# Products that nobody reads, issued in four waits of TensorE

## The diff under test

A helper issues `count` matmuls of 128x128 by 128x512 on the first part of `wMX`, each beginning anew in the same accumulator, with no semaphore raised. It is called with 20, 17, 12 and 9 products, 58 in all. Two waits are added, so that `wMX` is there to be read (`m_mx` 2) and so that VectorE has read the last scores out of `ps_P` (`m_ma` 4).

```diff
+        def pe_unread(pe, out, count):
+            for i in range(count):
+                pe.matmul(out, wMX[:, 128 * (i % 4):128 * (i % 4) + 128], wMX[:, 0:512],
+                          start=True, stop=True, skip_group_check=True)
+
         def pe_ffn_part(pe, g, h, kbs, first, final):
...
             pe.wait_ge(m_vt, 6)
             pe.wait_ge(m_dsm, 16)
+            pe.wait_ge(m_mx, 2)
+            pe_unread(pe, ps_D[0][:, :], 20)
             for g, h in ((0, 0), (0, 1), (1, 0)):
                 pe.wait_ge(m_t[1, g], 16)
                 pe.wait_ge(m_mx, 6)
...
                 if P:
                     pe_state(pe, a)
                 else:
+                    pe_unread(pe, ps_P[:, 0:512], 17)
                     pe.wait_ge(m_qw, 2)
                 pe_query(pe, P, 0)
                 pe_query(pe, P, 1)
+                if P == 1:
+                    pe.wait_ge(m_ma, 4)
+                    pe_unread(pe, ps_P[:, 0:512], 12)
                 pe_state(pe, b)
                 if P == 0:
+                    pe_unread(pe, ps_P[:, 0:512], 9)
                     pe.wait_ge(m_qw, 4)
                 pe_query(pe, P, 2)
```

## What the kernel has to compute

```python
def attn(hidden, wq):                        # 16 heads of 64, no softmax
    q = (hidden @ wq).reshape(B, N, H, hd).transpose(0, 2, 1, 3)
    xh = hidden.reshape(B, N, H, hd)         # keys and values are the input itself
    pre = jnp.tril(jnp.einsum('bhnd,bhdm->bhnm', q, xh.transpose(0, 2, 3, 1)))
    return jnp.einsum('bhnm,bhmd->bhnd', pre, xh.transpose(0, 2, 1, 3))

def ffn(x, wr, wi, bias):                    # a sparse matrix between two FFTs
    y = jnp.einsum('bnd,do->bno', jnp.fft.fft(x), jax.lax.complex(wr, wi))
    return jnp.real(jnp.fft.ifft(y)) + bias

x = x + 0.5 * ffn(layernorm(x), ...)         # x: 8 x 4096 x 1024, float32
x = x + attn(layernorm(x), wq)
x = x + 0.5 * ffn(layernorm(x), ...)
```

## Baseline

| | |
|---|---|
| time before, median of 3 runs | 954.35 us (953.81 to 954.9) |
| profiled execution, its own time | 954.7 us |
| its span on the slowest core (core 5) | 953.3 us |
| spans of cores 0 to 7 | 951.4, 952.9, 951.1, 952.6, 951.7, 953.3, 934.0, 935.1 us |
| mean granted clock of cores 0 to 7 | 0.954, 0.951, 0.951, 0.952, 0.953, 0.949, 0.980, 0.980 |
| TensorE matmul busy (core 5) | 890.5 us, 93% |
| VectorE busy | 754.1 us, 79% |
| ScalarE busy | 349.9 us, 37% |
| GpSimd busy | 279.3 us, 29% |

### Its profile

How to read it: one execution, slowest core, us unless ns; L and a number is a source line. 1 busy time by engine, 2 the same in 40 slices (tenths; PEclk the granted TensorE clock), 3 DMA queues, 4 the chain that set the end, 5 groups by cost and what they waited for, 6 DMA issues and landing times.

```text
span 953.3 us, 21294 instructions; the slowest of 8 cores (934.0 to 953.3 us)
## 1 busy us (share of the span) xinstructions
PE 890.5 (93%) x7892; PEld 566.6 (59%) x7892; DVE 754.1 (79%) x985; ACT 349.9 (37%) x411; POOL 279.3 (29%) x326
## 2 busy tenths in 40 slices
PE   0789779899999999999999999999999999999887
PEld 0567336565664757575757575666666665657653
DVE  4878778978586787979797969697979787858783
ACT  3656536252332334342424243433333333313220
POOL 0224422051231324142423232323323232302121
PEclk9989798878888999999999999999999999999999
DMA  8864636342434738373737464555454545232432
GB/s 257 272 171 105 170 67 139 85 89 45 106 73 89 134 67 156 67 155 46 166 57 138 86 136 84 126 88 123 90 121 97 117 91 125 53 89 46 116 62 89
DMA packets 213942, 104.74 MB, mean 110 GB/s; under 512 B 201169, under 2 KB 201297, under 8 KB 212817
## 3 DMA queue, kind: packets, MB, share of 16 engines
q1 hardware_dynamic: 213840, 103.37, 49.4%
q10 hardware_dynamic: 2, 0.02, 0.0%
HBM read 36.26 MB, written 16.78 MB: 56 GB/s over the span
## 4 chain that ended last, share of the span: by engine, by line
PE 77%; DVE 9%; issue 5%; DMA 3%; ACT 3%; POOL 2%; DVEq 0%; ACTq 0%; SPq 0%; POOLq 0%
PE ps_D L493 42%; PE ps_D L520 22%; PE ps_P L537 4%; PE ps_O L581 3%; PE ps_O L570 3%; PE ps_S L552 2%; DMA wst<-wf 2%; PE ps_D L503 1%; DVE bnst L964 1%; PE ps_all L605 1%; PE ps_all L607 1%; DVE R L995 1%; DMA R<-x 1%; DVE fold L1045 1%; ACT nb L729 1%
## 5 line engine op out<-in xcount | busy, mean ns | idle before, releaser
L493 PE MATMUL ps_D<-wMX,pT 128*128 128x512 f16 x1000 | 245.8, 390 | 3.0 <-DMA pT<-tk 2.1
L493 PE MATMUL ps_D<-wMY,pT 128*128 128x512 f16 x1000 | 244.2, 388 | 0.0
L400 POOL TENSOR_TENSOR R<-R,sbias 128x1024 f32<-128x1024 f32 x64 | 156.5, 2447 | 279.7 <-DVE sp L1019 135.7
L493 PEld LDWEIGHTS ps_D<-wMY,pT 128*128 128x128 f16 x1000 | 99.7, 100 | 124.2 <-issue 25.5
L493 PEld LDWEIGHTS ps_D<-wMX,pT 128*128 128x128 f16 x1000 | 93.5, 100 | 114.1 <-issue 25.7
L520 PE MATMUL ps_D<-qT,wQX 128*128 128x256 f16 x1024 | 139.4, 281 | 11.4 <-ACT wQX L846 6.6
L520 PE MATMUL ps_D<-qT,wQY 128*128 128x256 f16 x1024 | 138.8, 281 | 0.0
L964 DVE BATCH_NORM_STATS2 bnst<-R 128x6 f32<-128x512 f32 x192 | 123.9, 679 | 3.6 <-DMA R<-x 0.5
L995 DVE SCALAR_TENSOR_TENSOR R<-ps_D,scal,R 128x512 f32<-128x512 f32 x128 | 94.8, 741 | 36.9 <-PE ps_D L493 34.1
L761 ACT ACTIVATE sp<-sc 128x1024 f16<-128x1024 f32 x64 | 67.7, 1057 | 147.0 <-DVE sc L1011 147.0
L988 DVE SCALAR_TENSOR_TENSOR tk<-tk,nb 128x1024 f16<-128x1024 f16 x64 | 80.0, 1250 | 49.0 <-ACT tk L744 49.0
(11 more groups left out here) (87 smaller groups left out, 897.2 us busy)
## 6 DMA issues: line engine op xcount, KB each, us to landing
R<-x SPq DMA_DIRECT2D x32, 512.0 KB, 6.5
out<-R SPq DMA_DIRECT2D x31, 512.0 KB, 2.9
wst<-wf SPq DMA_DIRECT2D x8, 1024.0 KB, 20.4
wqA<-wq SPq DMA_DIRECT2D x12, 512.0 KB, 8.1
tst<-tab SPq DMA_DIRECT2D x2, 1024.0 KB, 17.8
wqB<-wq SPq DMA_DIRECT2D x4, 512.0 KB, 6.3
pT<-tk SPq DMA_TRANSPOSE x64, 4.4
sbias<-bias SPq DMA_DIRECT2D x1, 512.0 KB, 14.7
```

Of the source, the lines that this page charges most:

```text
L400: gp.tensor_tensor(r[:, :], r[:, :], sbias[:, :], op=ALU.add).then_inc(m_b[k], 1)
L493: last = pe.matmul(out[:, :], t[:, 1024 * v + 128 * kb:1024 * v + 128 * kb + 128], w[:, 1024 * kb + 512 * h:1024 * kb + 512 * (h + 1)], st ...
```

## Forecast, written ahead of the run

It took TensorE, almost never idle from the second pair to the tail, as the bound, so earlier gains reach the end: 954.35 - 2.5 - 0.5 = 951.3 us, range 932 to 956.

## Measured

New time over old: 0.9825, so faster.

The changed kernel takes 937.85 us (median; 936.94 to 938.16 in three of its four timed runs) against 954.08 us for the kernel before: a ratio of 0.9825, with an interval of 0.9806 to 0.9845. In the fourth run, of 973.11 us, all four cores of one die had a lower mean clock, 0.92 to 0.95, and it is not compared with the others.

What follows compares the result with a forecast made beforehand.

Steps and rivals of the forecast that it cites:

- its likeliest case: Whole kernel: the 0.81 clock stays and spared half clock brings 951.3 us; faster at all had a chance of 0.6.
- the case without the stretch: Filled waits keep all cores out of the 0.81 clock of about 154 to 310 us: near 933 us, one chance in five.
- 3.0 us of half clock spared: TensorE's restarts after waits: 2.5 us won after the 7.10 us wait, and 0.5 us net in the second pair.
- I forecast that it stays: Cores 0 to 5, about 154 to 310 us: the granted clock of 0.81 remains despite the filled waits.
- booked the group of 17 at 0: Queries' start at 142.40 us, slow at 1.87 us for eight: any gain only lengthens TensorE's wait for wQX until 154.02.
- 2.5 us behind the preparation: After the 7.10 us wait: two groups of six at half clock lose 2.56 us, nearly all booked as won.
- 0.5 us in the second pair: Second pair: net plus of 0.5 us, some half clock spared against the last group's cost of 0.8 us.
- VectorE waits for those products, so I book nearly all: Products after the 7.10 us wait: of 2.56 us lost at half clock, 2.5 us reach the end.
- charged 0.8 us: Last group, the 12 products: at most 2.9 us in a 2.13 us wait, so up to 0.8 us too long.
- The wait of 2.13 us: TensorE's wait at the last group's place, compared with at most 2.9 us for its 12 products.

## Afterwards

### Why the prediction was right on the direction and wrong on its likeliest case

**The main cause.** What decided the time is not the half clock behind four waits but a third clock, 0.81 of full speed, that most executions of the kernel before had on some pairs of cores from about 152 us on, for some 158 us (the stretch, below). The kernel before lost 16 to 19 us by it: in one execution its cores 0 to 5 took 951.1 to 953.3 us, its cores 6 and 7, without it, 934.0 and 935.1 us. On one chip 24 of 44 pairs of cores had a mean clock under 0.97 with the kernel before and 1 of 24 with the change; with the 17 products ahead of the first queries taken out it was 19 of 32, and the time went back from 937.00 to 954.73 us. So the 17 products, 3.84 us of work that nobody reads, are worth about 17.7 us there, and the other 41 without them nothing that shows (954.73 against 954.59 us for the kernel before).

**The forecast that it gets faster** was right, and the range held the time, for it reached down to the case without the stretch. That case was named, priced at 933 us (now 937.85) from the two cores that had escaped it, and given one chance in five. But the forecast of a gain rested on 3.0 us of half clock spared, with the stretch staying, and its figure of 951.3 us was 13.4 us off. Where the stretch stayed, with the 17 products taken out, there was no gain at all (954.73 against 954.59 us). So the direction was right by luck, through the case that was held less likely.

**The step that failed** is the sentence "I forecast that it stays". The prediction had seen that steady work later ran at 1.00, so that density does not bring the stretch, and that restarts might. It did not follow the cores back to what lies just ahead of 152 us: a wait of 4.24 us, then queries at half clock (1.87 us for eight matmuls, 1.04 at full clock), then the rise to full clock near 146 us. With the 9 products alone in the later wait the trace showed the stretch setting in at 149.7 us, some 4 us behind that rise and while products were running. All eight cores had that wait and that start, the two that stayed out of the stretch as well; so they make it likely and do not bring it each time. This is core 6 of the kernel before, at 1.04 us in place of 1.23 after the later wait:

```profile
141.16 1.87 PE L520 MATMUL ps_D<-qT,wQX 128*128 128x256 f16 x8 [4.25 <-ACT wQX L846]
...
147.35 1.04 PE L520 MATMUL ps_D<-qT,wQX 128*128 128x256 f16 x8
...
157.16 1.04 PE L520 MATMUL ps_D<-qT,wQX 128*128 128x256 f16 x8
```

The prediction booked the group of 17 at 0, since TensorE waits for ScalarE afterwards, and so missed what it does to the clock. For the half clock that the group saves directly, 0 came out right, but by another wait: with the 17 alone the third query started 10.7 us behind the first on every core, where it had been 11.4 to 12.9 us, so part of the gain passed the wait for `wQX`. The first query of the second pair, behind a wait for `qT`, came 46.0 to 46.6 us behind the first of all, against 46.1 to 47.0 us in the kernel before: there the gain was all but gone.

**The direct gain was over-sized**: 2.5 us behind the preparation and 0.5 us in the second pair, 3.0 us in all. Executions without any stretch took 937.5 to 939.4 us with the kernel before (seven, on two chips) and 935.8 to 938.3 us with the change (nine, in two other sets of runs): medians of 938.3 and 937.4, so about 1 us, though not measured side by side on one chip. The step that failed here is "VectorE waits for those products, so I book nearly all". Of 2.56 us of half clock on core 5, 1.49 us came back as a new wait: TensorE now reaches the products with the last parts of the matrix ahead of VectorE, which writes them (`wMY`). Counted from the start of the last product of the preparation, and in the mean of the eight cores, those products started 16.6 us behind it instead of 17.5, and the first queries 42.9 us instead of 43.4: 0.8 and 0.5 us earlier. VectorE had been only just ahead of TensorE all the time, and a wait that had not shown became the limit.

**The 12 products do not overrun.** The prediction charged 0.8 us. They took 2.75 us on core 5, and TensorE waited another 0.61 us for the state behind them. The wait of 2.13 us that the prediction compared them with was measured inside the stretch, where the queries ahead of it ran at 0.81 and ended later; in the same execution core 6, without the stretch, waited 2.84 us there. The half clock ahead of that place, which the prediction hoped to spare in part, was still there: with the change the mean clock from 180 to 200 us was 0.83 to 0.91 on seven of eight cores.

**Why 158 us at 0.81 cost only 16 to 19 us.** By an estimate, 158 us at 0.81 are 30 us of lost work if TensorE runs at full speed and without a pause otherwise. It does neither. In one execution of the kernel before, core 5, with the stretch, was busy for 890.5 of 953.3 us, and core 6, without it, for 867.1 of 934.0: 23.4 us more busy time and 4.1 us less waiting, which is the difference of 19.3 us. From 160 to 220 us TensorE was busy 55.5 of 60 us on core 5 and 52.0 on core 6; there the slower products took up time that it would otherwise have waited. A stretch that set in near 106 us cost one pair only some 13 us (945.6 and 946.4 us against 931 to 936 us for the other cores of that run).

**The level of the third clock.** The granted clock from 220 to 260 us was 0.81 on core 5 and 1.00 on core 6 of the kernel before. Eight matmuls of 256 columns took 1.23 us in the stretch and 1.04 us at full clock, and followed each other at 1.05 and 0.87 us, a ratio of 0.83; the durations show the level less exactly than the granted clock does. In the Trainium skill, under "TensorE: Matmul & The Clock Gate", Part 1 (the HAM clock gate), a peak-current limiter takes a whole die to 13/16 of the clock soon after a third core of it starts dense matmuls, and holds it while the load lasts. The level agrees with these traces. The rest of the rule does not agree with them. The stretch took two cores of a die and left the other two at 1.00 (cores 4 and 5 against 6 and 7), it ended after some 158 us in the middle of unchanged load, and all eight cores then ran dense products at 0.99 to 1.00 from 340 to 900 us. By that rule the change would have won nothing, for it adds load; the measurement decides. Thirteen executions longer than 965 us, of several kernels, the kernel before and the changed one among them, are nearer to the rule: all four cores of one die had a lower mean clock there (in one 0.82 on each). What slowed them is open, as none was traced.

**What stays open.** The runs show that the products across the wait decide, and that zeros do as well as the matrix (3 of 28 pairs, against 19 of 32 without them). They do not part the clock's rise from half to full, near 146 us, from the emptiness of the wait itself, since both go together; that the rise is the cause is argued and not shown. Not every start at half clock brings the stretch: with the change, cores 0, 1, 3 and 7 had a mean clock of 0.83 from 180 to 200 us, behind the wait for the second pair's `qT`, and kept 1.00 from 200 us on; and with the 17 alone, three cores started at half clock near 154 us and had no stretch. Nor does it need one: one pair had it from about 106 us, right behind products at full clock, and another from about 167 us. So the 17 products make the stretch rare, not impossible. The one execution of the whole change that had it on that chip took 962.58 us, some 8 us more than the kernel before usually takes, and why was not followed. Why the wait of 7.10 us after the preparation did not bring it in the kernel before, and whether the 12 products matter, was not settled.

### What to carry to other kernels

Look at the granted clock of every core, not of the slowest alone, before costing a filler product: where some cores of the same execution run a long stretch at 0.81 and others at 1.00, the difference of their spans is what there is to win, and a start at half clock a few microseconds ahead of the stretch is the place to try first, though cores outside the stretch can have it too. Fill that wait with products that nobody reads, even on zeros, and test the group by taking it out again on the same chip, over several executions, since chips differ (24 of 44 pairs on one, 11 of 52 on another, with the same kernel). A group that only wins back half clock is worth what the next wait leaves of it: here some 0.8 of 2.56 us, and 0.5 us by the next queries.

### What the runs showed of the hardware

- In the traces the 0.81 stretch has nearly the same length each time: from about 152 to 312 us on core 5 of the kernel before, from 106 to 266 us and from 167 to 325 us on cores of two other kernels, so about 158 to 160 us. The untraced executions longer than 965 us must hold more than that: with one stretch the mean clock is about 0.95, and in one of 1070.05 us it was 0.82 to 0.84 on four cores.
- It comes by pairs of cores. No trace shows it on one core of a pair alone, and one pair of a die can have it and the other not. In the thirteen executions longer than 965 us all four cores of one die had the low mean clock.
- It can lie on top of the half clock. In the kernel before, the queries at 189.61 to 192.84 us ran at half clock within it and came back to 0.81 and not to 1.00. The timeline of core 5 of the kernel before, 1.91 us being half clock and 1.23 us 0.81:

```profile
191.14 1.91 PE L520 MATMUL ps_D<-qT,wQX 128*128 128x256 f16 x8
192.84 1.41 PE L520 MATMUL ps_D<-qT,wQY 128*128 128x256 f16 x8
194.08 1.23 PE L520 MATMUL ps_D<-qT,wQX 128*128 128x256 f16 x8
```
